# Expert sums in four tables with two alternating scatter chains, and a last normalisation that sums on TensorE

## The diff under test

There are four tables. Of the first 24 pairs the even ones are scattered into tables 0 and 1 and the odd ones into tables 2 and 3, one scatter a pair; pairs 24 to 31 all go to tables 0 and 1. Tables 2 and 3 are cleared by copies within attention. They are read, unit by unit, once pair 23 has landed, and VectorE adds them during its last eight expert steps. At the end GpSimd adds that sum to table 0, and TensorE adds table 1 by two matmuls with the identity that accumulate in PSUM, where VectorE and ScalarE read the result. The Newton step goes; GpSimd computes the shift. All residual additions are VectorE's. Semaphores of the norms in attention are shared, and four fewer small operations write the index tables.

```diff
@@ attention, ScalarE, step 40
-                    act.dma_start(sums[2], sums[1]).then_inc(zeros_copied, 16)
+                    for n in (2, 3):
+                        act.dma_start(sums[n], sums[1]).then_inc(zeros_copied, 16)
@@ turns of the tables
-TURNS = 9
-
-
-def in_third_table(j):
-    return j % 3 == 2 and j < 3 * TURNS
+TURNS = 12
+
+
+def in_second(j):
+    return j % 2 == 1 and j < 2 * TURNS
 
 
 def scattered_earlier(j):
-    return sum((1 + in_third_table(i)) for i in range(j) if in_third_table(i) == in_third_table(j))
+    return sum(in_second(i) == in_second(j) for i in range(j))
@@ last_quad, VectorE: rows of the tables
-            third = slice(2, 3 * TURNS, 3)
+            second, first = slice(1, 2 * TURNS, 2), (slice(0, 2 * TURNS, 2), slice(2 * TURNS, EXPERTS // 2))
             for i in range(2):
-                half, other = slice(64 * i, 64 * i + 64), slice(64 - 64 * i, 128 - 64 * i)
-                target = index.to_third[:] if i else index.to_row[:, third]
-                dve.tensor_scalar(target[half], c_ps[1][half, third], -1.0, FAR + 2 * TABLE, ALU.mult, ALU.add).then_inc(index_done, 1)
-                dve.tensor_scalar(target[other], c_ps[1][other, third], 0.0, 2 * FAR, ALU.mult, ALU.add).then_inc(index_done, 1)
-                for cols in (slice(0, 3 * TURNS, 3), slice(1, 3 * TURNS, 3), slice(3 * TURNS, EXPERTS // 2)):
-                    dve.tensor_scalar(index.to_row[half, cols], c_ps[1][half, cols], -1.0, FAR + i * TABLE, ALU.mult, ALU.add).then_inc(index_done, 1)
+                half = slice(64 * i, 64 * i + 64)
+                for cols, table in ((second, 2 + i), (first[0], i), (first[1], i)):
+                    dve.tensor_scalar(index.to_row[half, cols], c_ps[1][half, cols], -1.0, FAR + table * TABLE, ALU.mult, ALU.add).then_inc(index_done, 1)
@@ experts: where the tables lie in SBUF, and PSUM
+        sum_ps = [t_ps, gu_ps, hT_ps, y_ps]
+
+        def summed_tile(u, t):
+            return sum_ps[u % 4][t // 2][:, (t % 2) * HID:(t % 2) * HID + HID]
...
-        x1, m2, m0 = (flat[:, i * SIZE:(i + 1) * SIZE].rearrange("p (t n) -> p t n", n=HID) for i in range(3))
-        m1 = w_late[:].rearrange("p e n -> p (e n)")[:, 0:SIZE].rearrange("p (t n) -> p t n", n=HID)
+        x1, m2, m3 = (flat[:, i * SIZE:(i + 1) * SIZE].rearrange("p (t n) -> p t n", n=HID) for i in range(3))
+        m0, m1 = w_late[:].rearrange("p e n -> p (e n)")[:, 0:SIZE].rearrange("p (t n) -> p t n", n=HID), m3
@@ experts, SyncE
-            sp.wait_ge(y_ready, last_pair(1))
-            sp.wait_ge(added[1], 32 * TURNS)
+            sp.wait_ge(y_ready, last_pair(2))
+            sp.wait_ge(added[1], 16 * TURNS)
             for u in range(UNITS):
-                first = 2 * TABLE + u * UNIT * P
-                sp.dma_start(unit(m2, u), tiles(sums[first:first + UNIT * P])).then_inc(loaded[u], 16)
+                first = u * UNIT * P
+                for dst, table in ((m2, 2 * TABLE), (m3, 3 * TABLE)):
+                    sp.dma_start(unit(dst, u), tiles(sums[table + first:table + first + UNIT * P])).then_inc(loaded[u], 16)
             sp.wait_ge(y_ready, PAIRS)
             sp.wait_ge(added[0], 16 * (PAIRS - TURNS))
             for u in range(UNITS):
                 first = u * UNIT * P
+                sp.wait_ge(joined, u + 1)
@@ experts, GpSimd
-                if in_third_table(j):
-                    scatter_half(j, 0)
-                else:
-                    scatter(j)
-                if j and in_third_table(j - 1):
-                    scatter_half(j - 1, 1)
+                pool.wait_ge(y_odd, j + 1)
+                if scattered_earlier(j):
+                    pool.wait_ge(added[in_second(j)], 16 * scattered_earlier(j))
+                pool.indirect_dma_start(sums, bass.IndirectOffsetOnAxis(to_row[:, j:j + 1], 0), y[:, j % Y_RING], None,
+                                        bounds_check=4 * TABLE - 1, oob_is_err=False, compute_op=ALU.add).then_inc(added[in_second(j)], 16)
+            link = Links(pool, pool_chain, 0, 0)
+
+            def shift_of(u):
+                pool.wait_ge(rstd_ready, u + 1)
+                if u >= 2:
+                    pool.wait_ge(normed, u - 1)
+                link(pool.tensor_tensor(centre[:, u % 2], mv[:, u % 2, :, 0], rstd[:, u % 2], ALU.mult))
+                pool.tensor_tensor(shift[:, u % 2], kept.shift[:, u * UNIT:(u + 1) * UNIT], centre[:, u % 2], ALU.subtract).then_inc(shift_ready, 1)
+
             for u in range(UNITS):
-                pool.wait_ge(loaded[u], 48)
-                pool.tensor_tensor(unit(m0, u), unit(m0, u), unit(m2, u), ALU.add).then_inc(summed, 1)
-                if u >= 2 and on_pool(u - 2):
-                    if u == 3:
-                        pool.wait_ge(x1_in, 16)
-                    pool.wait_ge(normed, u - 1)
-                    pool.tensor_tensor(unit(m0, u - 2), unit(m0, u - 2), unit(x1, u - 2), ALU.add).then_inc(done[1], 1)
-            for n, count in enumerate((PAIRS - TURNS, 2 * TURNS)):
+                pool.wait_ge(loaded[u], 64)
+                pool.tensor_tensor(unit(m0, u), unit(m0, u), unit(m2, u), ALU.add).then_inc(padded, 1)
+                if u:
+                    shift_of(u - 1)
+            shift_of(UNITS - 1)
@@ experts, VectorE
+                u = s - (PAIRS + 3 - UNITS)
+                if u >= 0:
+                    dve.wait_ge(loaded[u], 32)
+                    dve.tensor_tensor(unit(m2, u), unit(m2, u), unit(m3, u), ALU.add).then_inc(joined, 1)
...
-                link(dve.tensor_tensor(unit(m0, u), unit(m0, u), unit(m1, u), ALU.add))
+                if u >= 2:
+                    dve.wait_ge(mv_ready, u - 1)
+                    dve.wait_ge(shift_ready, u - 1)
                 for t in range(UNIT):
-                    last = dve.bn_stats(stats[:, t], m0[:, u * UNIT + t])
+                    last = dve.bn_stats(stats[:, u % 2, t], summed_tile(u, t))
                 link(last)
-                if u >= 2:
-                    dve.wait_ge(normed, u - 1)
                 for t in range(UNIT):
-                    last = dve.bn_aggr(mv[:, u % 2, t], stats[:, t])
-                last.then_inc(var_ready, 1)
+                    last = dve.bn_aggr(mv[:, u % 2, t], stats[:, u % 2, t])
+                last.then_inc(mv_ready, 1)
+                if u:
+                    residual(u - 1)
                 dve.wait_ge(root_done, u + 1)
-                mean, var, r = mv[:, u % 2, :, 0], mv[:, u % 2, :, 1], rstd[:, u % 2]
-                link(dve.reciprocal(r, root[:, u % 2]))
-                link(dve.tensor_tensor(newton[:], r, r, ALU.mult))
-                link(dve.scalar_tensor_tensor(newton[:], var, EPS, newton[:], ALU.add, ALU.mult))
-                link(dve.tensor_scalar(newton[:], newton[:], -0.5, 1.5, ALU.mult, ALU.add))
-                link(dve.tensor_tensor(r, r, newton[:], ALU.mult))
-                link(dve.scalar_tensor_tensor(shift[:, u % 2], mean, -1.0, r, ALU.mult, ALU.mult))
-                dve.tensor_tensor(shift[:, u % 2], shift[:, u % 2], kept.shift[:, u * UNIT:(u + 1) * UNIT], ALU.add).then_inc(rstd_ready, 1)
-                if u and not on_pool(u - 1):
-                    residual(u - 1)
@@ experts, ScalarE
-                    at = m0[:, u * UNIT + t]
-                    last = act.activation(at, at, ACT.Identity, bias=shift[:, u % 2, t:t + 1], scale=rstd[:, u % 2, t:t + 1])
+                    last = act.activation(m0[:, u * UNIT + t], summed_tile(u, t), ACT.Identity, bias=shift[:, u % 2, t:t + 1], scale=rstd[:, u % 2, t:t + 1])
@@ experts, TensorE
+            for u in range(UNITS):
+                pe.wait_ge(padded, u + 1)
+                if u >= 4:
+                    pe.wait_ge(normed, u - 3)
+                for k in range(2):
+                    bank = sum_ps[u % 4][k][:]
+                    for n, table in enumerate((m0, m1)):
+                        half = unit(table, u)[:, 2 * k:2 * k + 2].rearrange("p t n -> p (t n)")
+                        last = pe.matmul(bank, ident[:], half, start=(n == 0), stop=(n == 1))
+                last.then_inc(summed, 1)
```

More of the change, by code:

```diff
@@ L341, in attention @@
         table_ready, table_read = sem("table_ready"), sem("table_read")
-        zeroed, zeros_out, zeros_copied = sem("zeroed"), sem("zeros_out"), sem("zeros_copied")
+        zeros_out, zeros_copied = sem("zeros_out"), sem("zeros_copied")
         kv_in, q_in, o_in = sem("kv_in"), sem("q_in"), sem("o_in")
@@ L359, in attention @@
         passed, copied, weight_done, weight_out = sem("passed"), sem("copied"), sem("weight_done"), sem("weight_out")
-        y_mv, x1_mv, x_mv, y_rstd, x1_rstd, x_rstd = (sem(n) for n in ("y_mv", "x1_mv", "x_mv", "y_rstd", "x1_rstd", "x_rstd"))
+        quad_mv, x_mv, quad_rstd, x_rstd = (sem(n) for n in ("quad_mv", "x_mv", "quad_rstd", "x_rstd"))
         score_done, biased_done, penalty_done, masked, picked_done, product_done, total_done = (
@@ L474, in _ @@
             sp.wait_ge(weight_out, 32 * (QUADS - 2))
```

(109 more changed lines are left out.)

## The program it belongs to

```python
x = x + layernorm(attention(layernorm(x)))      # 16 heads, 4 key/value heads, head size 128, causal, rope
x = x + layernorm(moe(layernorm(x)) + shared)   # 64 experts, top 6 in 4 of 8 groups, inner size 96
# moe: each token's rows go to its six experts (up to 48 kept slots here), and
#      segment_sum(gathered * weight, token) adds their outputs up again
# shared: silu(h @ ws_gate) * (h @ ws_up) @ ws_down
# layernorm(x) = (x - mean) / sqrt(var + 1e-5)
```

## Baseline

| what | value |
|---|---|
| median of 3 runs | 2110.24 us (2109.83 to 2123.09) |
| profiled execution | 2121.3 us, its span 2119.5 us |
| busy over the span | TensorE 89%, VectorE 64%, GpSimd 61%, ScalarE 54% |
| last scatter lands | about 2051 us from the span's start |
| VectorE busy, 2060 to 2115 us | 48.88 of 55 us, TensorE's granted clock 0.50 |
| granted clock, 1960 to 1990 us and 1990 to 2028 us | 0.61 and 0.59 |
| DMA in 2028 to 2051 us | busy share 0.72, 202 GB/s |

### One profiled run, no edit

One profiled execution on the slowest core, in us unless ns is written; L12 is line 12 of the kernel. 1 busy time (PEld: TensorE's weight loads), 2 busy tenths in 40 slices (PEclk: granted clock), 3 DMA queues, 4 the chain that ended last, 5 costly groups with the idle time before them and its releaser, 6 DMA issues. The chain is left out here.

```text
span 2119.5 us, 34272 instructions
## 1 busy us (share of the span) xinstructions
PE 1886.7 (89%) x11782; PEld 1568.5 (74%) x11782; DVE 1357.2 (64%) x3198; ACT 1153.3 (54%) x2632; POOL 1302.9 (61%) x1057
## 2 busy tenths in 40 slices
PE   5999999998999999999999999999999999776720
PEld 4888888887888888877888888877888888543310
DVE  5666666676667667666666767756666777652228
ACT  3657565655566655565665656555655555322313
POOL 5758584858566666666484757576666655215843
PEclk8999999999999999999999999999999999895655
DMA  4003000001100100000200100011001000487364
GB/s 176 12 26 101 7 20 6 21 6 51 56 21 6 41 6 26 6 31 21 66 11 11 36 6 26 6 51 35 21 6 41 16 1 26 161 327 229 58 190 148
DMA packets 74233, 111.77 MB, mean 53 GB/s; under 512 B 10790, under 2 KB 54772, under 8 KB 72928
## 3 DMA queue, kind: packets, MB, share of 16 engines
q1 hardware_dynamic: 61040, 88.42, 12.5%
q0 software_dynamic: 8544, 12.73, 2.6%
q10 hardware_dynamic: 4480, 8.44, 1.2%
HBM read 81.90 MB, written 35.47 MB: 55 GB/s over the span
## 5 line engine op out<-in xcount | busy, mean ns | idle before, releaser
L563 PE MATMUL s_ps<-kT,q 128*128 128x512 f32 (+3 forms) x2304 | 598.5, 378 | 16.8 <-ACT probs L960 8.3
L826 DVE TENSOR_TENSOR pT<-t_ps,pT 128x512 fp32r<-128x512 f32 (+3 forms) x768 | 401.6, 551 | 329.1 <-ACT pT L971 328.1
L563 PEld LDWEIGHTS s_ps<-kT,q 128*128 128x128 f32 x2304 | 409.2, 195 | 61.8 <-ACT probs L960 14.2
L588 PE MATMUL av_ps<-pT,v 128*128 128x512 f32 x1728 | 437.3, 399 | 0.0
L813 DVE TENSOR_REDUCE neg_max<-s_ps 128x1 f32<-128x640 f32 (+7 forms) x512 | 384.1, 750 | 70.5 <-PE s_ps L563 64.7
L1122 POOL TENSOR_TENSOR k_roped<-raw,sinT 64x512 f32<-64x512 f32 x316 | 406.6, 1287 | 24.3
L960 ACT ACTIVATE probs<-s_ps,neg_max 128x640 f32<-128x640 f32 (+7 forms) x512 | 381.2, 745 | 68.4 <-DVE neg_max L813 66.9
L971 ACT ACTIVATE pT<-t_ps 128x512 fp32r<-128x512 f32 (+3 forms) x768 | 348.2, 489 | 128.0 <-PE t_ps L573 122.4
L1119 POOL TENSOR_TENSOR k_roped<-raw,cosT 128x512 f32<-128x512 f32 x158 | 204.0, 1291 | 278.8 <-ACT raw L932 259.9
L588 PEld LDWEIGHTS av_ps<-pT,v 128*128 128x128 f32 x1728 | 316.0, 190 | 59.8
L573 PE MATMUL t_ps<-k_ident,probs 128*128 128x128 f32 x2304 | 341.5, 275 | 14.7 <-DVE pT L826 10.4
(11 more groups left out here) (234 smaller groups left out, 1882.0 us busy)
## 6 DMA issues: line engine op xcount, KB each, us to landing
w_early<-in_expert_w SPq DMA_DIRECT2D x5, 2560.0 KB, 26.7
k_staged<-in_wpack SPq DMA_DIRECT2D x47, 256.0 KB, 2.8
k_staged<-in_wpack SPq DMA_DIRECT2D x16, 512.0 KB, 3.7
w_early<-sums SPq DMA_DIRECT2D x16, 512.0 KB, 8.5
e_w_late<-in_expert_w SPq DMA_DIRECT2D x3, 2560.0 KB, 21.4
sums<-sums ACTq DMA_DIRECT2D x1, 4144.0 KB, 15.7
k_xw<-in_x SPq DMA_DIRECT2D x4, 1024.0 KB, 5.6
k_xb<-in_x SPq DMA_DIRECT2D x4, 1024.0 KB, 5.2
```

Source lines behind the costliest of these rows:

```text
L563: last = pe.matmul(out, q[:, macro % 2, a, h, int(big)], kT[:, g % 2, s, lo:hi], start=(n == 0), stop=(n == 2))
L588: last = pe.matmul(av_ps[:], v[:, g % 2, a, j], pT[:, s, part_slot(p) + j], start=(j == 0 and n == 0), stop=(j == blocks - 1 and n == 2))
L826: dve.tensor_tensor(lo, t_ps[n % 2][:, 0:count * P].rearrange("p (j n) -> p j n", n=P), hi.bitcast(F32), ALU.subtract).then_inc(t_lo, 1)
```

## Timing with the edit

Run time went down by 0.68%.

| | before | after |
|---|---|---|
| median | 2114.80 us (10 runs, 2109.83 to 2123.09) | 2099.82 us (10 runs, 2097.04 to 2105.51) |
| ratio after to before | | 0.9932, 95% interval 0.9916 to 0.9947 |
| span of the profiled run | 2119.5 us | 2095.2 us |

What follows compares the result with a forecast made beforehand. It took GpSimd's issuing to bound the middle of the expert stage and VectorE's order the last normalisation. From 2110 us, 5 for the scatters and 8 for the last stage came off: 2097 us, range 2083 to 2111.

Steps and rivals of the forecast that it cites:

- Scatters, net gain forecast 5 us: Scatters behind the expert pairs: one scatter a pair and two chains gain time, part is given back; 5 us gain left.
- The start: First expert pairs, while weights still load: two chains from the first pair on gain perhaps 4 us more.
- The middle: Middle of the expert stage: GpSimd's 3.9 us a pair falls to 3.3, TensorE then binds at 3.5; 18 pairs gain 6 us.
- The end: Scatters 24 to 31: one chain of eight beside 8 MB of reads, steps 4.5 to 7.7 us, VectorE waiting 5.1; 5 us back.
- Last stage, gain forecast 8 us: Last normalisation: a four-tile unit falls from 7.2 to 5.2 us; seven periods save 14 us, less 4 and 2.
- longer first unit: Last normalisation: the first unit of four tiles takes longer after the change, costing 4 us of the 14 saved.
- meetings on GpSimd: Last normalisation after the change: meetings on GpSimd take 2 us of the 14 saved.
- the named loop: Last normalisation: reciprocal, two small GpSimd operations (about 0.8 us), ScalarE 2.1, residual; about 4.6 us a unit.
- the reading of the Newton step: Last normalisation before the change: Newton steps meet GpSimd's adds, with means of 0.94 and 0.69 us for work of 0.16.
- The rival, no gain because TensorE stays at 1.2 GHz: Last stage at about 7 us a unit, scatter tail loses the cadence's gain; about 2116 us, no separate chance given.

## Review

### Why the prediction was right, and where its terms were off

The prediction was 2097 us from a median of 2110.24, 13 us less. Measured were 2099.82 us against a median of now 2114.80, a gain of 14.4 us by the ratio. The main cause of the gain is the last normalisation: it fell from 68.4 to 58.5 us, and with the new last stage alone in the kernel before the time fell by 9.3 us. Within it the Newton step is the cause: its four operations taken out of the old kernel, and nothing else, took the last stage to 59.9 us and the time down by 8.9 us, as much within the intervals as the whole new last stage. The scatters give the rest: alone they took 4.4 us off.

**Scatters, net gain forecast 5 us: right in sum, by luck, since both halves were about twice too small.** The forecast put 6 us on GpSimd's issuing, 4 on the two chains at the start, and 5 back at the end. In the two traces the start (scatter 0 to 9) went from 47.1 to 38.4 us, the middle (9 to 24) from 58.4 to 48.7, and the end (24 to the last landing) from 36.7 to 48.8: 8.7 and 9.7 gained, 12.1 given back, 6.3 net. Two mistakes cancelled.

- The start: two alternating chains mean that the second scatter need not wait for the first to land. Before, it was issued 9.1 us after the first (1908.91 and 1918.03 us), and now 3.3 us (1900.80 and 1904.10). That alone is 5.8 of the 8.7 us, where 4 had been said for all of it.
- The middle: the forecast let TensorE bind at 3.5 us a pair at its low clock, 0.4 us less than before. (18 pairs, as it counted, would make that 7 us and not 6; the stretch holds 15.) In the profiled run its granted clock was 1.00 from 1945 to 1984 us, where it had been 0.57 in the like stretch before, and a pair took GpSimd's 3.24 us instead of 3.9. In three variants with the same code in this stretch the clock was 0.80, 0.69 and 0.62, some of the scatters stood 3.54 us apart, and the stretch gained 8.8, 8.0 and 7.4 us instead of 9.7. So the forecast rate exists, but it held for a part of the pairs at most. What raised the clock is open.
- The end: the forecast counted the longer chain, the extra reads and VectorE's wait, but sized them from one disturbed step and one load. VectorE idled 11.9 us for the first early load, so the next scatter came 5.4 us late, and three scatter steps beside 8 MB of reads were 7.8, 8.1 and 5.6 us instead of 4.5. With those reads and additions left out the stretch was 35.6 us instead of 48.8; no run parts the wait from the reads. In the kernel before, 4 MB of reads had already cost 5.1 us in this stretch. So of the 12.1 us given back about 8 are the added reads and the wait, and about 4 the longer single chain; this split is an estimate.

**Last stage, gain forecast 8 us: right side and near size (9.9), from the wrong loop.** The forecast put seven periods of 7.2 us before and 5.2 after, 14 us, less 4 for a longer first unit and 2 for meetings on GpSimd. From reciprocal to reciprocal the traces have 6.98 and on average 4.97 us, 14.1 us in seven periods; the first reciprocal comes 16.5 us after the last landing instead of 11.5, 5.0 lost; GpSimd's two small operations took 0.20 us each, with no meeting; and the end behind the last reciprocal is 0.8 shorter. That the 5.2 came so near is luck. It was chosen between TensorE at its low clock (5.5) and a loop of reciprocal, shift, ScalarE and residual (4.6). What sets the pace is mostly a loop that the forecast did not see: GpSimd adds the next unit only after the shift of the one before, so reciprocal, shift, add 2.31, TensorE 3.71, statistics 1.8 and the end of a residual stand in series, 9.68 us for two units. With the add moved one unit ahead the last stage fell from 58.5 to 51.6 us, and then the named loop did bind, at 4.03 us and not 4.6. TensorE's sum cost 6.28 us in the first unit, begun at the low clock, and 3.71 later at the high one, where 5.5 and about half had been said.

**The step that failed in the reading of the Newton step:** the forecast explained its cost by meetings with GpSimd's adds, from means of 938 and 687 ns for work of 160. With the step out, the two operations that followed took the same 938 and 686 ns in its stead. Of the 8.5 us, 6.4 are the plain work and gaps of four short operations on eight units and 2.0 a third meeting that went. In the new last stage the meetings end because GpSimd makes the shift itself: it stands idle until VectorE has the reciprocal ready, and adds only afterwards. With the Newton step put back there, its operations took 161 to 170 ns each, and the last stage grew by 6.8 us: 4.0 are five passes through the step on the chain that ended last, and 2.9 are TensorE's sums, two of which ran at a granted clock of 0.72 instead of 1.00.

The timeline of the kernel before shows such a meeting:

```profile
2092.03 4.63 POOL L1753 TENSOR_TENSOR w_early<-w_early 128x1024 f32<-128x1024 f32 x2
2092.03 0.18 DVE L1809 RECIPROCAL e_rstd<-e_root 128x4 f32<-128x4 f32 x1 [0.36 <-ACT e_root L1859]
...
2092.25 2.14 DVE L1810 TENSOR_TENSOR e_newton<-e_rstd 128x4 f32<-128x4 f32 x1
2094.42 2.26 DVE L1811 SCALAR_TENSOR_TENSOR e_newton<-e_mv,e_newton 128x4 f32<-128x4 f32 x1
2096.72 0.17 DVE L1812 TENSOR_SCALAR e_newton<-e_newton 128x4 f32<-128x4 f32 x1
```

An operation on four elements a partition, begun 0.22 us into an add of GpSimd, ends with that add, and the next one ends with the second add, at about 2096.7. The reciprocal, which reads one tile, began together with the first add and took its plain 0.18 us. The Trainium skill (SBUF — State Buffer, "Who interferes with whom") states that a VectorE instruction with two SBUF inputs contends with a GpSimd instruction that reads SBUF, and that the later one waits until the earlier has finished. The trace agrees: 2.14 and 2.26 us for work of 0.16. What the runs add is that the wait is not tied to one operation: it went to the next one with two inputs.

**The rival, no gain because TensorE stays at 1.2 GHz:** it did not come about. The clock was 0.50 for the first 9 us of the stage and 0.87 on average over the next 46.

Left open: the profiled runs of the two kernels also differ by 8.1 us before the first scatter, and the timed ratio (11 to 18 us of gain by its interval, against 16.2 without these 8.1) leaves no room for that as an effect of the change. The variant with GpSimd's adds one unit ahead was 11.2 us faster than the changed kernel by the ratios and 6.9 by the last stage in its trace.

### What to carry to other kernels

In a stage that one engine's order sets, four tiny operations a turn are worth their plain time on every turn, here 0.8 us of 7.0, and dropping operations that wait for another engine need not drop the wait: here two waits of three passed to the operations behind. Look for the loop that passes through every engine's program order, an add of the next unit placed behind a shift included, before pricing one engine. Reads moved under a serial chain of small transfers are not free: 8 MB of them and one wait cost 13 us, where the faster start and middle of the chains had won 18.

### What the runs showed of the hardware that was not expected

- The granted clock of the same expert code was 1.00, 0.96, 0.80, 0.69 and 0.62 in five runs with one scatter a pair (changed kernel, early reads out, Newton step back, adds ahead, scatters alone; 1945 to about 1984 us, in the third 1950 to 1993), and the pair took 3.24 us in the first two and up to 3.54 in the others. A profile of one run can thus be off by 0.3 us a pair.
- Four float32 matmuls with the identity, 512 columns each (one unit), took 3.71 us at the high clock and 6.28 us where they began at the low one; in one run three of four units on the last chain took 5.1 to 5.4 us at a granted clock of 0.72.
- An indirect scatter that adds took 3.7 us from issue to landing with nothing beside it, 8.3 us beside the last weight loads, and 10.8 us beside the 4 MB load of the residual's rows; a step of a chain of them took 4.5 us alone and up to 8.1 beside the early reads.
